# First attention pass: sums one place behind, scores reduced for four chunks at once

**Trace summary.** How to read it: one execution, slowest core, us unless ns; L and a number is a source line. 1 busy time by engine, 2 the same in 40 slices (tenths; PEclk the granted TensorE clock), 3 DMA queues, 4 the chain that set the end, 5 groups by cost and what they waited for, 6 DMA issues and landing times. The chain is left out here.

```text
span 3464.5 us, 60639 instructions
## 1 busy us (share of the span) xinstructions
PE 2897.8 (84%) x15715; PEld 1840.8 (53%) x15715; DVE 2560.3 (74%) x6632; ACT 1946.2 (56%) x6316; POOL 2176.8 (63%) x2289
## 2 busy tenths in 40 slices
PE   5799899999997995777777767799999897888886
PEld 4666555555565553555555544577777653333332
DVE  8899789999976554888888843799999874444444
ACT  0478655555531552777777832688888753333333
POOL 1777677777756533666666355777777314777774
PEclk9999899999998997999999988899999996555555
DMA  6334488888841878777766555877777444333334
GB/s 179 104 106 121 140 263 261 263 267 264 259 102 41 290 319 328 247 213 205 208 204 199 130 169 175 231 225 227 228 227 227 124 195 161 103 104 103 103 103 103
DMA packets 260606, 651.46 MB, mean 188 GB/s; under 512 B 66781, under 2 KB 115626, under 8 KB 253498
## 3 DMA queue, kind: packets, MB, share of 16 engines
q0 software_dynamic: 141840, 474.50, 45.5%
q1 hardware_dynamic: 118442, 173.08, 15.5%
HBM read 505.42 MB, written 145.27 MB: 188 GB/s over the span
## 5 line engine op out<-in xcount | busy, mean ns | idle before, releaser
L2132 POOL DMA_INDIRECT a_rows<-table,met x568 | 557.6, 982 | 261.3 <-issue 135.1
L3708 PE MATMUL ps<-rows_in,hot_w 128*128 128x256 f32 x832 | 453.5, 658 | 94.2 <-ACT hot_w L3670 51.0
L1330 POOL DMA_INDIRECT rows_in<-table,met x416 | 411.4, 989 | 142.5 <-issue 113.8
L3658 POOL DMA_INDIRECT rows_in<-table,met x416 | 406.4, 977 | 144.2 <-issue 120.9
L3733 DVE TENSOR_TENSOR xs<-xs,ps 128x256 f32 x416 | 175.1, 421 | 305.1 <-PE ps L3708 300.7
L3708 PEld LDWEIGHTS ps<-rows_in,hot_w 128*128 128x128 f32 x832 | 199.9, 295 | 347.8 <-ACT hot_w L3670 179.1
L3670 ACT ACTIVATE hot_w<-hot,met 128x128 f32<-128x128 f32 x416 | 166.8, 402 | 374.1 <-PE ps L3708 353.1
L2608 PE MATMUL ps<-a_rows,a_hot 128*128 128x260 f32 x1136 | 316.4, 402 | 18.0 <-DVE acc L2614 12.7
L2132 POOL DMA_INDIRECT xs<-table,met x264 | 258.7, 980 | 115.3 <-issue 62.4
L833 POOL DMA_INDIRECT records<-rec,rows x241 | 257.6, 1069 | 89.0 <-issue 72.6
L2614 DVE TENSOR_TENSOR acc<-acc,ps 128x520 f32 x416 | 287.2, 690 | 34.4 <-PE ps L2608 13.6
(11 more groups left out here) (491 smaller groups left out, 6482.2 us busy)
## 6 DMA issues: line engine op xcount, KB each, us to landing
a_hot_t<-one_hots SPq DMA_DIRECT2D x104, 256.0 KB, 4.4
table<-stage SPq DMA_DIRECT2D x25, 1024.0 KB, 3.8
rows_in<-table,met POOLq DMA_INDIRECT x832, 3.7
one_hots<-hot_t SPq DMA_DIRECT2D x52, 256.0 KB
dst_row<-slot_rows SPq DMA_DIRECT2D x51, 256.0 KB, 5.0
by_dst<-dst_rows SPq DMA_DIRECT2D x25, 512.0 KB
by_dst<-lo_rows SPq DMA_DIRECT2D x24, 512.0 KB
a_rows<-table,met POOLq DMA_INDIRECT x568, 3.8
```

The source lines that it names most:

```text
L1330: e.indirect_dma_start(self.rows[:, n % self.RING, 0:2 * D], None, self.table, bass.IndirectOffsetOnAxis(ap=self.b.met[:, n, R_SRC:R_SRC + ...
L2132: e.indirect_dma_start(self.row(n, 0, self.width), None, self.table, bass.IndirectOffsetOnAxis(ap=b.met[:, n, self.word:self.word + 1], ax ...
L3658: e.indirect_dma_start(self.rows[:, n % self.RING, :], None, self.table, bass.IndirectOffsetOnAxis(ap=self.b.met[:, n, R_REL:R_REL + 1], a ...
L3708: e.matmul(b.ps[:, n % self.BANKS, 0:D], self.hot_w[:, n % GRP_H, :], self.rows[:, n % self.RING, :], start=True, stop=True).then_inc(self ...
```

**Starting point.**

- time, median of 3 runs: 3470.45 us (3464.97 to 3470.89)
- time of the profiled execution: 3466.38 us, span 3464.5 us
- weighing in the first attention pass (L2513): first start 1386.6 us, last 1997.9 us
- PE busy, whole span: 2897.8 us (84%)
- DVE busy, whole span: 2560.3 us (74%)
- ACT busy, whole span: 1946.2 us (56%)
- POOL busy, whole span: 2176.8 us (63%)
- mean granted TensorE clock: 0.885 of full speed

**Computes.**

```
q_att = einsum('nhd,rhde->rnhe', q, relation_att)
v_msg = einsum('nhd,rhde->rnhe', v, relation_msg)
score = sum(q_att[etype, col_idx] * k[row_idx], axis=-1) * relation_pri[etype] / sqrt(d_k)
m     = segment_max(score, col_idx)
ex    = exp(score - m[col_idx])
denom = segment_sum(ex, col_idx)
agg   = segment_sum(ex / denom[col_idx] * v_msg[etype, row_idx], col_idx)
```

**Patch.** The constant LAG says how many places TensorE's sum stands behind ScalarE's weighting. In the first pass it is 0: TensorE sums chunk n in the place in which ScalarE weighs it, and VectorE adds chunk n-1 there. In the second pass it is 1, the order of before. The reduction of the scores is issued once for two pairs (four chunks, 128x1024 elements in, 128x16 out) instead of once for each pair; the buffer of products has four places instead of two. Three steps of TensorE and ScalarE stand one place later: the turning of the scores (6 to 7), the turning back of the maxima (13 to 14), and ScalarE's copy of the one-hot matrices (2 to 3 of each four chunks).

```diff
@@ -2297,15 +2297,15 @@
                     self.weigh_vector(e, n)
                 if w < NW:
                     chain(w, i, False)
-                if n >= 2:
-                    add(n - 2)
+                if n >= self.LAG + 1:
+                    add(n - self.LAG - 1)
                 for ahead, pair in self.SCORES.get(i, ()):
                     if w + ahead < NW:
                         self.score_vector(e, w + ahead, pair)
                 if w < NW:
                     chain(w, i, True)
-        add(NCH - 2)
-        add(NCH - 1)
+        for n in range(NCH - self.LAG - 1, NCH):
+            add(n)
 
     def scalar(self, e):
 
@@ -2325,7 +2325,7 @@
                     if i == 0:
                         e.wait_ge(self.exped, self.w0 + w)
                     self.weigh_scalar(e, n)
-                if n % GRP_H == 2 and 0 <= n // GRP_H + 1 < NCH // GRP_H:
+                if n % GRP_H == self.HOT_AT and 0 <= n // GRP_H + 1 < NCH // GRP_H:
                     hot_rows(n // GRP_H + 1)
                 if w < NW and i == self.CHAIN["ends_in"][0] + 2:
                     e.wait_ge(self.chain, self.chained(w, "open"))
@@ -2403,8 +2403,8 @@
         for w in range(NW + 1):
             for i in range(WIN):
                 n = WIN * (w - 1) + i
-                if n >= 1:
-                    total(n - 1)
+                if n >= self.LAG:
+                    total(n - self.LAG)
                 if n % GRP_H == 1 and 0 <= n // GRP_H + 1 < NCH // GRP_H:
                     turn_hot(n // GRP_H + 1)
                 for ahead, pair in self.FETCHES.get(i, ()):
@@ -2414,7 +2414,8 @@
                     chain(w, i)
                 if n >= 0 and i == 0:
                     scale_up(w - 1)
-        total(NCH - 1)
+        for n in range(NCH - self.LAG, NCH):
+            total(n)
 
     def launch(self, first_sync, beside, done_sync, before_vector, after_gpsimd):
         with self.b.nc.Block() as block:
@@ -2447,19 +2448,20 @@
     AGG, SUMS = (2, 3, 6), 3
     SCORES = {9: [(1, 0)], 12: [(1, 1)], 15: [(1, 2)], 0: [(0, 3)], 1: [(0, 4)], 3: [(0, 5)], 4: [(0, 6)], 5: [(0, 7)]}
     FETCHES = {7: [(1, 0)], 9: [(1, 1)], 12: [(1, 2)], 15: [(1, 3)], 0: [(0, 4)], 1: [(0, 5)], 3: [(0, 6)], 4: [(0, 7)]}
-    TURNS = {"score": 6, "ends": 9, "spread": 12, "back": 13}
+    TURNS, HOT_AT = {"score": 7, "ends": 9, "spread": 12, "back": 14}, 3
+    LAG = 0
     CHAIN = {"run": (7, True), "most": (8, False), "ends_in": (8, True), "carry": (10, False), "lead": (10, True), "tail": (11, False),
              "through": (11, True), "picked": (12, True), "most_1": (13, False), "fall": (13, True), "below": (14, False)}
 
     def __init__(self, b, seg, own, acc, table, q_parts):
         super().__init__(b, seg, own, self.name, H1, acc, table, R_REL, 2 * D + H1, q_parts, None, lent=12)
-        self.prod = b.sb("a1_prod", [P, 2, 2, D], F32, own)
+        self.prod = b.sb("a1_prod", [P, 4, 2, D], F32, own)
 
     def fetched_by(self, n):
         return (self.c0 + n) // 2
 
     def scored_by(self, w):
-        return (w + 1) * (WIN // 2)
+        return (w + 1) * (WIN // 4)
 
     def weights(self, s, m):
         return self.rows(s, m)[:, :, 2 * D:2 * D + H1]
@@ -2488,16 +2490,19 @@
         s = self.slot(n)
         for m in (n, n + 1):
             e.wait_ge(self.seg.arrived[self.slot(m)], self.here(m))
-        if pair >= 2:
-            e.wait_ge(self.scored, pair - 1)
+        if pair >= 4:
+            e.wait_ge(self.scored, pair // 2 - 1)
         e.wait_ge(self.fetched, self.fetched_by(n + 2))
-        e.tensor_tensor(self.prod[:, pair % 2, :, :], b.ps[:, pair % 2, :].rearrange("p (c f) -> p c f", c=2),
+        e.tensor_tensor(self.prod[:, pair % 4, :, :], b.ps[:, pair % 2, :].rearrange("p (c f) -> p c f", c=2),
                         self.rows(s, 2)[:, :, 0:D], ALU.mult).then_inc(self.product, 1)
+        if j % 2 == 0:
+            return
         e.wait_ge(self.product, pair + 1)
-        if j == 0 and w >= 2:
+        if j == 1 and w >= 2:
             e.wait_ge(self.chain, self.chained(w - 2, "below"))
-        e.tensor_reduce(self.score[:, w % 2, 2 * j * H1:2 * (j + 1) * H1],
-                        self.prod[:, pair % 2, :, :].rearrange("p c (h f) -> p (c h) f", h=H1), AX_X, ALU.add).then_inc(self.scored, 1)
+        e.tensor_reduce(self.score[:, w % 2, 2 * (j - 1) * H1:2 * (j + 1) * H1],
+                        self.prod[:, pair % 4 - 1:pair % 4 + 1, :, :].rearrange("p a c (h f) -> p (a c h) f", h=H1), AX_X, ALU.add
+                        ).then_inc(self.scored, 1)
 
     def weigh_vector(self, e, n):
         return None
@@ -2533,7 +2538,8 @@
     SUMS = 2
     SCORES = {2: [(0, None)]}
     FETCHES = {8 + k: [(1, k)] for k in range(WIN // 2)}
-    TURNS = {"score": 3, "ends": 7, "spread": 10, "back": 13}
+    TURNS, HOT_AT = {"score": 3, "ends": 7, "spread": 10, "back": 13}, 2
+    LAG = 1
     CHAIN = {"run": (4, True), "most": (5, True), "ends_in": (6, True), "carry": (8, False), "lead": (8, True), "tail": (9, False),
              "through": (9, True), "picked": (11, True), "most_1": (12, True), "fall": (13, False), "below": (14, False)}
```

**Estimate beforehand.** VectorE was taken as the fullest engine (85.9 of 100 us) in a first pass in line with all that follows. The merged reduction's 18 us off, with the shift removing no work, gave 3452 us, between 3430 and 3471.

**Outcome.** New time over old: 1.003, so close to no change.

The changed kernel takes 3478.63 us (median of 11 runs, 3474.88 to 3480.64); the kernel before, run beside it, 3468.75 us. The ratio is 1.003 (95% interval 1.0021 to 1.004): 10 us slower. The profiled execution has a span of 3476.4 us against 3464.5 us. The difference lies in the changed pass: from the first to the last start of the weighting it lasts 2011.1 - 1387.6 = 623.5 us, before 1997.9 - 1386.6 = 611.3 us, 12.2 us more; all else together differs by 0.3 us.

A forecast was written before the change was run, and what follows sets the result against it.

The forecast's parts named there:

- ScalarE runs ahead of TensorE, so a sum in the same place mostly finds its weights: First attention pass: ScalarE waits 61.9 us in 400 for one-hot matrices, so TensorE's sum beside its weighting seldom waits.
- The term of 18 us: VectorE, first pass: one reduction of 1024 elements for two of 512 saves 0.17 us, 104 times, 18 us.
- The shift: no work removed, VectorE's waits for the sum unchanged, TensorE's wait for the scores perhaps won back: First pass, sums and additions moved: no work saved, VectorE's waits stay about 30.5 us, TensorE's 26.4 us may return (400 us).
- The other side: First pass: TensorE's waits for ScalarE's weights, 20.0 us in 400, about double, adding 30 us: about 3482 us; slower 0.13.
- the first term: VectorE's merged reduction in the first pass, said to save work for certain: 104 x 0.17 = 18 us.

**Why the prediction was wrong.**

**The main cause.** The prediction was 3452 us (3430 to 3471), the measured time is 3478.6 us against 3468.75 us before. The change lets TensorE sum a chunk in the place in which ScalarE weighs it, but ScalarE takes the next window's exponentials ahead of the weighting of a window's last chunk. So at the end of 25 of the 26 windows TensorE stands still for about 1.9 us at that chunk's sum, close behind 1.0 to 1.7 us of waiting for the maxima. With that last weighting moved ahead of the exponentials, and nothing else changed, the kernel took 3446.4 us, 0.9927 of the kernel before: the standing still turned a gain of 23 us into a loss of 10 us.

**Late weights and slow clock.** TensorE's granted clock also falls to half for some 3 us in most windows, for 7 or 10 us in some. To tell the two costs apart, the windows of each trace are sorted by whether the clock fell in them. A window is counted from one turning of the maxima to the next; the first and the last are left out, so there are 23 of each kernel:

| kernel | windows at full clock | their mean | mean of all 23 |
|---|---|---|---|
| before | 6 | 23.54 us | 23.87 us |
| changed | none | | 24.27 us |
| changed, 12 unused products while TensorE stands at the last chunk | 21 | 23.46 us | 23.46 us |
| changed, last weighting ahead of the exponentials | 9 | 22.10 us | 22.98 us |

At full clock the late weights cost 23.46 - 22.10 = 1.36 us a window, by estimate 34 us over 25 windows: about all that the shift and the merge win (23.54 - 22.10 = 1.44 us a window). The slow clock costs the changed kernel another 0.81 us a window, 21 us in all by this estimate; the kernel with the unused products, in which the weights came as late but the clock stayed up, took 3454.9 us, 22 to 24 us less. The slow clock costs about as much, 0.88 us a window, in the kernel with the order turned, and only 0.33 us in the kernel before. So by these rows the changed kernel and the kernel before would be about equal at full clock, and the 10 us between them are what the clock takes more. These are estimates: no run had both the order turned and a full clock throughout, and windows in which the clock stays up may differ from others in more than that. Like products in the kernel before raised its clock from 0.94 to 0.97 and left its time at 3469.2 us.

**The step "ScalarE runs ahead of TensorE, so a sum in the same place mostly finds its weights".** This is the step that failed. The forecast read it from the total of ScalarE's waits for the one-hot matrices, 61.9 us in 400, an average over a window. At the window's end ScalarE is not ahead: it waits for the chain's last step (24.3 us in 17 waits before, 48.0 after) and has a chunk left to weigh behind it. The rows to read were those of the timeline around the exponentials. TensorE's weight loads waited 28.2 us in 400 for ScalarE's weights before and 82.9 us after. Its products stood still 51.8 us there for them, before 0.8 us, and 17 windows x 1.9 us = 32 us of that were at the last chunk.

**The term of 18 us: the merged reduction saves 0.17 us, 104 times.** The work was sized well: 1220 ns instead of 2 x 686 ns is 0.152 us each, 16 us in all, and VectorE's busy time with the merge alone fell by 9.5 us in 400. The step from busy time to elapsed time failed. With the merge alone the kernel took 3469.45 us, ratio 0.9998: VectorE's wait for the sums rose from 30.5 to 42.1 us in 400, TensorE's for the scores from 26.4 to 33.9 us and for the maxima from 28.5 to 37.9 us. VectorE was the fullest engine, at 86 of 100 us, and less work for it did not shorten the pass. The waits suggest that the steps which VectorE and TensorE hand each other set the length of a window, but no run isolates which. The clock may have a part in it: the waits for the maxima became longer, 2.2 us instead of 1.7 us, and 21 of 23 windows had a slow stretch instead of 17.

**The shift: no work removed, VectorE's waits for the sum unchanged, TensorE's wait for the scores perhaps won back.** It was won back: of 26.4 us in 400 nothing is left, and VectorE's waits for the sum fell from 30.5 to 23.4 us. But the shift alone, with the old reductions, took 3514.1 us, 45 us more than before, and the merge took 35 us of that off again, though it saves only 16 us of work. The slow clock is where the merge helps. With the shift alone it lasted some 10 us in 12 of 23 windows, and they took 26.6 us against 24.6 us for the other 11; in the changed kernel it lasted so long in 2. Ten windows of 2 us make 20 of the 35 us, by estimate. Why the merge spares the kernel these stretches was not tried.

**The other side.** The prediction named TensorE's wait for ScalarE's weights as the strongest way to a loss, with 3482 us. That was the mechanism, and its time is 3.4 us from the measured one, but by luck. It took the waits to double and they tripled, it counted 18 us of gain from the merge that brings nothing alone, it left out the clock, and it looked for the waits in every place instead of at the last chunk. Its chance was put low, at 0.13, because the first term was counted as certain.

**The copy.** ScalarE's copy of the one-hot matrices moved one place later, between two weightings of the critical stretch. It looked like a cost of 12 us (0.47 us in each of 26 windows). Put back alone, it made the kernel take 3528.9 us; ScalarE then waited 90.4 us in 400 for the turned matrices instead of 25.8 us.

**What to carry to other kernels.**

Before a consumer is moved closer to its producer, look for the one place of the loop in which the producer does something else first; a total of waits does not show it, the timeline around that place does. Where engines hand each other steps in program order, take busy time saved on the fullest engine as nothing until the waits say that this engine is what the others wait for. Pauses of TensorE cost by themselves and through the clock. A few unused products in the pause show what the clock costs, but not that the rest is small: here removing the pause won more than keeping the clock up, and the slow clock stayed. Sorting the windows of a trace by whether the clock fell in them gives both prices, and without a run.

**What the runs showed of the hardware.**

TensorE's granted clock fell without a single long pause. In one window of the changed kernel it stood still for 1.66 us, worked for 0.27 us and stood still for 1.94 us, and ran from there at its lower level: six products of a fetch took 1.49 us against 0.82 us. This lasted some 10 us in two windows, 7 us in one and 3 us in the other 20. Twelve products, 1.48 us of work, inside the second pause kept the clock at 1.00 in 21 of 23 windows. In the kernel before one pause of 1.68 us went ahead of a fall in 17 windows and of none in 6. The Trainium skill, page "TensorE: Matmul & The Clock Gate", section "What's actually happening", says that the clock has two levels, 1.2 and 2.4 GHz, and none between. The trace agrees: stretches of 4 us inside the slow part show 0.50, most others 1.00, and the values between are of stretches in which it changed.

VectorE's reductions of 512 and 1024 elements took 686 and 1220 ns, so by estimate an element costs (1220 - 686) / 512 = 1.04 ns and an instruction 152 ns more. The Trainium skill, page "Vector Engine (DVE) Microarchitecture Reference", gives the same slope, 1.0417 ns, in the paragraph "Rate slope and fixed cost", and about 75 ns for an instruction after overlap in the queue; the durations here hold twice that.
